# Six matmuls of constants ahead of the normalised rows' transposes, in a four-block transformer on eight cores

### What does this kernel compute?

```python
def _L0(x, ctx):      # normalises after each part
    x = _layernorm(x + _attn(x, x, x, causal=True), ln1_g, ln1_b)
    x = _layernorm(x + _attn(x, ctx, ctx, causal=False), ln2_g, ln2_b)
    return _layernorm(x + _moe(x), ln3_g, ln3_b)         # 8 experts, top 2

def _L1(x, ctx):      # quantised attention, GEGLU
    h = _ln(x, ln1_g, ln1_b);  x = _attn(h, h) + x
    h = _ln(x, ln2_g, ln2_b);  x = _attn(h, ctx) + x
    h = _ln(x, ln3_g, ln3_b);  a, g = split(h @ ff_w1 + ff_b1)
    return a * gelu(g) @ ff_w2 + ff_b2 + x

def _L2(q):           # causal attention, 16 heads of 64
    return causal_attn(_ln(q), _ln(context rows)) @ wo + bo + q

def _L3(x, ctx):      # self-attention, cross-attention, GELU
    x = x + self_attn(_ln(x)); x = x + cross_attn(_ln(x), ctx)
    return x + gelu(_ln(x) @ fc_w + fc_b) @ proj_w + proj_b
```

### What was edited?

In each of the nine layers that normalise their input, TensorE issues six matmuls after the gap steps and before it waits for xn. Each multiplies the bf16 identity (112x112) by the bf16 causal mask (112x448), both of them constants in SBUF, into the bank "turned0", and nothing reads the result. They wait for nothing of this layer but the ring bank that the first transpose waits for as well, they come before that transpose in TensorE's order, and they are the same in all nine places.

```diff
@@ -33,6 +33,7 @@
 NRING = 4
 NP = 5
+BEATS = 6
 NT = 3
@@ -576,6 +577,10 @@
                         if kind == "ctr":
                             pe.wait_ge(s["ctok_normed"], 1)
                         elif L.pre:
+                            if a[0] == 0:
+
+                                for i in range(BEATS):
+                                    pe.matmul(TP[0][0:T, 0:4 * T], ident16[0:T, 0:T], causal16[:], start=True, stop=True)
                             pe.wait_ge(s["xn_done"], plan.normed["ln", L.name] + 1)
                         else:
                             wait_x(pe, L)
```

### Where does the old version spend its time?

The page is one execution under the profiler, slowest core; times in us unless marked ns, Lnnn a source line. Parts: engine busy times, 40 slices in busy tenths (PEclk is TensorE's granted clock), DMA queues, the critical chain, the costliest instruction groups (busy, mean ns, idle before and its releaser), DMA issues.

```text
span 293.1 us, 5195 instructions; the slowest of 8 cores (288.4 to 293.1 us)
## 1 busy us (share of the span) xinstructions
PE 238.7 (81%) x1770; PEld 198.0 (68%) x1770; DVE 180.6 (62%) x469; ACT 139.0 (47%) x405; POOL 27.2 (9%) x68
## 2 busy tenths in 40 slices
PE   1997699759999999973694997999877777799576
PEld 1765468539999998752473786788865554579365
DVE  2556589666778676677658984433563764589510
ACT  2281179425444454467612994326270280378411
POOL 0003100020000000022112440100000101000010
PEclk9998799956999999997556555799999995599859
DMA  5999999996199999992000000000000000000000
GB/s 133 254 214 295 298 275 315 312 301 201 65 282 276 311 289 306 298 320 81 0 2 1 1 3 0 1 2 0 0 2 0 0 3 0 0 3 2 0 0 18
DMA packets 23033, 35.67 MB, mean 122 GB/s; under 512 B 1960, under 2 KB 19568, under 8 KB 22384
## 3 DMA queue, kind: packets, MB, share of 16 engines
q1 hardware_dynamic: 23008, 35.35, 40.6%
HBM read 35.23 MB, written 0.11 MB: 121 GB/s over the span
## 4 chain that ended last, share of the span: by engine, by line
PE 48%; DVE 15%; ACT 14%; issue 12%; DMA 7%; POOL 2%; SPq 0%; ACTq 0%; DVEq 0%; POOLq 0%
PE ring L596 9%; ACT P L871 8%; PE ring L755 8%; DMA late_w<-in_L_xattn_e_w_dram 6%; PE attn_out L766 5%; PE ring L734 4%; PE turned L678 4%; PE ring L655 4%; ACT P L881 3%; PE attn_out L741 3%; PE attn_out L714 2%; ACT P_turned L892 2%; DVE P_turned L1192 2%; DVE negm L1165 2%; DMA attn_w<-in_L_xattn_sa_wk_dram 2%
## 5 line engine op out<-in xcount | busy, mean ns | idle before, releaser
L678 PE MATMUL turned<-ident,P 112*125 112x112 f32 (+1 forms) x208 | 41.8, 323 | 5.7 <-ACT P L881 2.8
L678 PEld LDWEIGHTS turned<-ident,P 112*125 112x125 f32 (+1 forms) x208 | 32.9, 206 | 15.6 <-DVE P_turned L1192 5.7
L871 ACT ACTIVATE P<-ring,negm 112x112 f32<-112x112 f32 (+1 forms) x80 | 34.7, 448 | 17.0 <-DVE negm L1165 16.3
L755 PEld LDWEIGHTS ring<-hT,late_w 128*128 128x128 f32 x256 | 33.7, 206 | 1.0 <-DMA late_w<-in_L_xattn_e_w_dram 0.8
L755 PE MATMUL ring<-hT,late_w 128*128 128x112 f32 x256 | 33.6, 288 | 0.4 <-DMA late_w<-in_L_xattn_e_w_dram 0.4
L1165 DVE TENSOR_REDUCE negm<-ring 112x1 f32<-112x375 f32 (+1 forms) x44 | 24.5, 561 | 10.6 <-PE ring L663 5.5
L1192 DVE TENSOR_TENSOR P_turned<-turned,P_turned 125x336 f16<-125x336 f32 (+1 forms) x44 | 23.4, 532 | 7.5 <-ACT P_turned L892 7.5
L655 PE MATMUL ring<-keys_context_plain,keys_self 128*112 128x375 f16 x96 | 23.6, 364 | 3.9 <-DVE keys_self L1111 3.5
L972 POOL TENSOR_TENSOR nrm<-nrm,neghalf 112x1 f32<-112x1 f32 x11 | 6.2, 568 | 196.6 <-DVE nrm L1037 196.6
L892 ACT ACTIVATE P_turned<-turned 125x336 f16<-125x336 f32 (+1 forms) x44 | 21.0, 478 | 2.3 <-PE turned L678 2.2
L871 ACT ACTIVATE P<-ring,negm,dmul 112x112 f32<-112x112 f32 (+1 forms) x32 | 17.6, 561 | 7.0 <-POOL negm L980 7.0
(11 more groups left out here) (170 smaller groups left out, 461.1 us busy)
## 6 DMA issues: line engine op xcount, KB each, us to landing
late_w<-in_L_xattn_e_w_dram SPq DMA_DIRECT2D x16, 1024.0 KB, 12.7
ff_w<-in_L_xattn_ff_w_dram SPq DMA_DIRECT2D x1, 2048.0 KB, 20.3
late_w<-in_L_xattn_wkv_dram SPq DMA_DIRECT2D x1, 2048.0 KB, 15.6
rows<-in_rows_dram SPq DMA_DIRECT2D x1, 1680.0 KB, 17.4
ff_w<-in_L_xattn_ff_w_dram SPq DMA_DIRECT2D x1, 1024.0 KB, 17.6
late_w<-in_L_xattn_wq_dram SPq DMA_DIRECT2D x1, 1024.0 KB, 11.7
late_w<-in_L_xattn_wo_dram SPq DMA_DIRECT2D x1, 1024.0 KB, 17.8
late_w<-in_L_xattn_fc_w_dram SPq DMA_DIRECT2D x1, 1024.0 KB, 13.3
```

What stands on the lines that cost most here:

```text
L678: last = pe.transpose(TP[j % 2][0:w, i * T:(i + 1) * T], P[0:T, j % NP, i * w:(i + 1) * w], ident[0:T, 0:T])
L755: last = pe.matmul(to[:, i * T:(i + 1) * T], expert[e % SLOTS][0][:, kt, m * 128:(m + 1) * 128], hT[:, kt, :], start=False, stop=i == GM - ...
L871: last = act.activation(P[0:T, j % NP, cs], frm[0:T, cs], ACT.Exp, bias=negm[:, j % 4, i:i + 1], scale=scale, accum_out=sums[:, parity(L), ...
```

### How fast was the old version?

| | before |
|---|---|
| median of 3 runs | 293.83 us (293.46 to 294.01) |
| profiled execution, its own time | 294.99 us |
| its span on the slowest core (core 0) | 293.1 us |
| spans of the eight cores | 288.4 to 293.1 us |
| mean granted TensorE clock of the cores | 0.842 to 0.864 |
| PE busy | 238.7 us (81%) |
| DVE busy | 180.6 us (62%) |
| ACT busy | 139.0 us (47%) |
| chain that ended last | PE 48%, DVE 15%, ACT 14%, issue 12%, DMA 7% |

### What was expected?

The prediction took the chain last matmul, normalisation, transposes, hT, first projection to set the end at nine places. It summed 293.8 + 5.0 (beat delay) - 3.5 (clock gain) = 295.3 us and predicted 295.2 us, range 291.8 to 297.4.

### Did it help?

Change in run time: +0.59%.

The kernel with the beats takes 295.9 us (median of 20 runs), and the one before 294.16 us in the same comparison. The ratio is 1.0059, 95% interval 1.0046 to 1.0073, so it is slower by 1.7 us.

The account below looks back on a forecast made before the run.

Parts of the forecast that it names:

- its first step: At all nine places a layer's end is set by the chain through the transposes, so holding them back moves it almost one for one.
- The price of a beat: Six matmuls of 448 columns, at 0.43 ns a column, cost an estimated 1.15 us at 2.4 GHz, 2.3 us at 1.2 GHz.
- TensorE comes last in three places: In first and second cross-attention and GEGLU, context matmuls end after xn is ready; every beat is delay, three times 1.15 us.
- perhaps 1: First cross-attention: about 1 us perhaps returned if the beats bring the clock up before the first dense work.
- The sum of losses, 4.5 to 5.5 us: Three times 1.15 us, 0.3 and 0.35 in two short gaps, up to 1.4 at 247 us; 5.0 used in the sum.
- charged with up to 1.4 us of delay at the lower clock: Place at 247 us, last cross-attention: the clock is half and the beats do not fit, so up to 1.4 us is lost.
- The two places where TensorE had waited 0.89 and 0.80 us: Two short gaps for xn where the beats do not fit, losing 0.3 and 0.35 us at full clock.
- The gain, 3.5 us: A clock raised before dense work returns up to 2.5 us per place; expected in about half the places, 3.5 us taken back.
- the rise 4 to 6 us into nearly unbroken work: The clock rises only after 4 to 6 us of nearly unbroken TensorE work, so beats bring it in about half the places.
- The other two long stages: Last cross-attention (247 us) and last layer: up to 2.5 us back each if the beats bring the clock up early.
- The slowest core counts: The time is set by the slowest of eight cores, so lucky clocks on one core do not help.

### Why the kernel became slower, and where the prediction was right and where not

In this part a beat is one of the six added matmuls, the wait is the time from the end of the normalised rows (xn) to the start of hT (the turned rows), and the stage is the time from there to the next layer's normalised rows. Waits and stages are means over cores, of kernels with beats in the place in question against kernels without. Six other kernels were run beside the one after, each with the beats in some of the nine places only or with other beats.

**The main cause.** Two layers of the second block, its cross-attention and its GEGLU layer, reach the transposes of the normalised rows with TensorE coming last: its context matmuls end after the rows are ready. In the kernel before, on core 0, the rows were ready at 151.47 us, and the context matmuls that began at 148.83 us ran to 153.54 us; in the GEGLU layer the rows were ready at 186.31 us and the context matmuls ended at 187.16 us:

```profile
151.06 0.41 DVE L1048 TENSOR_SCALAR xn<-x,mv,nrm 112x256 f32<-112x256 f32 x1 [0.69 <-POOL nrm L972]
...
185.36 1.80 PE L603 MATMUL ring<-late_w,cnT 128*112 128x256 f32 x4
185.90 0.41 DVE L1048 TENSOR_SCALAR xn<-x,mv,nrm 112x256 f32<-112x256 f32 x1 [0.69 <-POOL nrm L972]
```

TensorE does its matmuls in the order of the program, so six matmuls put there are six matmuls ahead of the transposes. With beats in these two places alone the kernel took 297.9 us (ratio 1.0106, 1.0068 to 1.0144); with twelve in each, 299.2 us (1.016, 1.0124 to 1.0196). Over eight cores the wait grew by 2.7 us with six beats (1.0 and 1.7), and by 4.8 us with twelve, while the stages behind did not change. The seven other places gave back about half: with beats only in the six places where TensorE had been idle, the kernel was faster, 0.9976 (0.9956 to 0.9997), and in the first cross-attention alone they changed nothing, 0.999. The waits and stages of the places that have beats, added up against kernels without, also give what the mean core over all runs shows: +2.7 for +2.6 us with six beats in the two places, +4.9 for +4.7 with twelve, -1.3 for -1.3 in the six, and, in the kernel's own trace, +0.7 for +0.7 in all nine.

**The forecast of slower, 295.2 us, held (295.9 us), and its closeness is in part luck.** It was the sum of a loss of 5.0 us and a gain of 3.5 us. The loss was taken 1.6 us too large and the gain 1.2 us, so that the errors nearly cancelled. That what holds back the transposes moves the end almost one for one, its first step, was right: 2.7 us of longer waits made the mean core 2.6 us slower.

**The price of a beat was right.** Worked out from the columns of other matmuls, six beats were to take 1.15 us at the upper clock and 2.3 us at the lower. In the traces six took 1.13 us at the upper clock (151.84 - 150.71 us, second cross-attention of the kernel after, core 0) and 2.23 us at the lower (249.60 - 247.37 us, last cross-attention of the kernel with beats only there, core 5).

**That TensorE comes last in three places, and that all of it is delay there, was right in two.** These are the first block's cross-attention and the second block's cross-attention and GEGLU layer. In the second block the waits grew by 0.9 and 1.6 us and nothing came back. In the first block's cross-attention the wait grew by 0.6 us and the stage behind was 0.75 us shorter; the sum is -0.1 us with a standard error of 0.2. The prediction had allowed "perhaps 1" back.

**The sum of losses, 4.5 to 5.5 us, was too large: all waits together grew by 3.4 us on the mean core.** The biggest part of the miss is the last cross-attention, charged with up to 1.4 us of delay at the lower clock. With wide beats there, 17 of 24 cores had the upper clock in time and lost next to nothing, and the other seven lost about 1 us; the mean is 0.3 us. The first cross-attention, charged with 1.15 us, lost 0.6. The two places where TensorE had waited 0.89 and 0.80 us, charged with 0.3 and 0.35 us, lost 0.06 and 0.14. Only the GEGLU layer lost more than its 1.15 us, 1.6: there the clock was low under part of the beats on 12 of 16 cores, and six took up to 2.1 us.

**The gain, 3.5 us, was too large: 2.3 us came back on the mean core.** The prediction took it from the router, the last layer and the last cross-attention, up to 2.5 us each where the clock comes up early, in about half of the places, and from the first cross-attention. The clock did so on 17 of 24 cores in the last cross-attention, but on 3 of 16 in the last layer. The step that failed outright is the router, where TensorE works at 0.50 behind a long wait. On 14 of 16 cores with beats there, the clock rose 5.2 to 8.3 us behind the rows, hardly sooner than without (5.6 to 8.5 us). On the other two it was up around the rows, and the stage was not shorter either: 64.7 us on core 0 of the kernel after (1.00 until 2.6 us behind the rows), and 66.4 us on core 1 of the kernel with beats only in the six waiting places (1.00 until 10.0 us behind them), for 64.55 us without beats. On all 64 profiled cores of the eight kernels the first gate of the experts came 7.30 to 7.32 us behind the rows, at whatever clock. What bounds it is not TensorE but VectorE's pass over an expert's weights, the router's softmax and choice on VectorE and ScalarE, and a table load. Here are the rows ready and the first gate of the kernel after, core 0, and behind it TensorE, which now sits idle:

```profile
60.96 0.41 DVE L1053 TENSOR_SCALAR xn<-x,mv,nrm 112x256 f32<-112x256 f32 x1 [0.67 <-POOL nrm L977]
...
62.40 2.80 DVE L1264 TENSOR_TENSOR P<-late_w,P 128x1024 f16<-128x1024 f32 x2
...
67.28 1.28 ACT L936 ACT_TABLE_LOAD   x1
...
68.69 0.53 ACT L916 ACTIVATE gate<-ring 128x448 f32<-128x448 f32 x1
...
70.36 1.52 PE L771 MATMUL attn_out<-P,hid 128*112 128x256 f16 x12 [1.52 <-DVE hid L1282]
```

And the same gate before, where the rows were ready at 62.59 us:

```profile
69.90 0.53 ACT L911 ACTIVATE gate<-ring 128x448 f32<-128x448 f32 x1
```

From the rows to the gate it is 7.32 us after and 7.31 us before. The faster matmuls ended in a wait of 1.5 us for VectorE. On the core with the clock up for 10 us this is plainer still. TensorE (the first busy time of a row) was busy for 1.85 us of the 5 us before 70 us; then, in its dense work, the clock fell to 0.50 for 3.4 us (the mean of the second row is 0.57):

```profile
65.00:70.00 5.00, 1.85 (x17) 1.68 (x17) 3.79 (x17) 3.50 (x6) 0.00 (x0) 1.00 0.91 264
70.00:74.00 4.00, 4.00 (x23) 3.90 (x22) 1.39 (x2) 0.00 (x0) 0.00 (x0) 0.57 0.04 12
```

That this fall made the stage longer is not shown by an experiment; half the clock for 3.4 us costs an estimated 1.7 us, and the stage was 1.8 us longer. The prediction put the rise 4 to 6 us into nearly unbroken work; on core 0 of the kernel before it came 6.7 us into it in the router and 5.3 us in the last layer. In the prediction a row of a busy TensorE at half clock was read as time that a faster clock returns; what releases the next step behind it was not looked up.

**The other two long stages did what the prediction said, in part of the cores.** In the last cross-attention the stage fell from 31.6 to 30.4 us on the mean, and to 30.0 to 30.2 us where the clock rose in time. In the last layer three of 16 cores had the clock up before the hidden layer and took about 10.8 us for wait and stage together, against about 13.4 us in the other cores. Here is a window of one of the three, core 5 of the kernel after, in its hidden layer; on core 0 of the kernel before, the first 5 us of the hidden layer ran at 0.51:

```profile
279.00:280.00 1.00, 1.00 (x11) 1.00 (x10) 0.00 (x0) 0.69 (x2) 0.00 (x0) 1.00 0.00 0
```

That it is the work in the beats which raises the clock is shown for the last cross-attention: with six matmuls of 16 columns in place of 448, the clock came up for good only 7.8 to 8.5 us behind the rows on all eight cores, and no core's stage came near 30 us (31.1 to 31.9). The Trainium skill says the same in TensorE: Matmul & The Clock Gate, section "What's actually happening": "the default state is throttled, and activity releases the throttle". Its remark there that one kernel shows other numbers of slow matmuls from run to run agrees with the 17 and 7 cores here, which ran the same instructions in the last cross-attention with a stage of 30.0 to 30.2 us or of 31.1 to 31.5 us.

**The slowest core counts: this was right, and it matters as much as the sum.** Over all runs the mean core became 0.7 us slower (291.1 to 291.8 us), but the slowest of the eight 1.6 us (292.6 to 294.2 us), since the spread between cores grew (standard deviation 0.9 to 1.5 us). The delay in the second block comes on every core; the gain comes on some, and the slowest of eight is likely to be one that goes without. With beats only in the last cross-attention, four cores of the profiled execution had a stage of 30.1 to 30.2 us, the other four lost what they gained to a longer wait, and the kernel's ratio was 0.9995.

**What stays open.** The third block's stage was 0.5 us longer with beats and the next layer's 0.6 us shorter; the prediction had neither. They cancel, and in the kernel after the clock's fall lies in the earlier of the two on four cores; what moves it was not tested. The kernel with six matmuls of 16 columns in the last cross-attention was faster than before by 0.35% (0.9965, 0.9945 to 0.9986) in stages that its edit does not touch, and no run tells why.

### What carries over to other kernels?

Before filler work goes into an engine's queue, look at each place for which comes last: the data, or the engine itself. Where the engine comes last, the filler is delay to nearly its full length; where it waits, the filler is free up to the length of the wait at the clock that rules there, so one number of beats for all places does not fit. In this kernel, six beats were free in a wait of 2.8 us even at 1.2 GHz (2.2 us), and cost 0.9 and 1.6 us where TensorE came last. A stage that TensorE fills at half clock is worth a faster clock only if no other engine releases its next step, and a gain that comes only on some cores is hardly seen in a time set by the slowest of eight.

### What was not expected of the hardware?

A higher mean clock and a slower kernel went together (0.871 against 0.852 on the mean of all runs, and 1.0059 in time). The same instructions fell into two groups, with nothing between: in the last cross-attention a wait of 0.4 to 0.8 us with a stage of 30.0 to 30.2 us, or a wait of 1.5 to 1.7 us with a stage of 31.1 to 31.5 us. The granted clock splits the same way. On the 17 cores of the first group it was 1.00 from 0.3 to 1.8 us ahead of the rows on and stayed there for more than 25 us; on the seven of the second it rose 0.9 to 1.5 us behind the rows, when the beats were nearly or just over, fell once more, and came up for good 7.8 to 8.4 us behind them, as late as without beats (7.6 to 9.0 us on 32 cores).
